# A second bank for the expert sums of even tiles, the rank behind the phase's jobs, and another order of GpSimd's scatters and sends

### What does this kernel compute?

```python
def gnn(x, adj, W, b, alpha):
    deg = adj.sum(-1)
    deg = where(deg != 0, deg, 1.0)
    d = deg ** -0.5
    a_plus = d[:, :, None] * adj * d[:, None, :] + max(alpha[0], 1e-10) * eye(N)
    h = einsum('bnm,bmf->bnf', a_plus, x)
    return einsum('bnf,pf->bnp', h, W) + b

def ffn(x, gamma, beta, Wr, br, W1, b1, W2, b2):
    xn = (x - mean(x)) * rsqrt(var(x) + 1e-5) * gamma + beta
    top_vals, top_idx = top_k(xn @ Wr + br, 2)              # 2 of 8 experts
    w_full = one_hot_weights(softmax(top_vals), top_idx)
    y = 0
    for e in range(8):                                     # 128 -> 256 -> 128
        h = gelu(xn @ W1[e] + b1[e])
        y = y + (h @ W2[e] + b2[e]) * w_full[..., e, None]
    return y

x = x + gnn(layernorm(x), adj, W, b, alpha)
x = x + ffn(layernorm(x), gamma, beta, Wr, br, W1, b1, W2, b2)
```

### Which lines change?

The second layer of even jobs writes to columns 256 to 511 of the bank `RB`, which the ranks also use, and that of odd jobs stays in `Y`. So the second layer of job j waits for the combine of job j - 2; that of an even job also waits until VectorE has read the last rank out of `RB`, and a rank waits for the combine of the last even job issued before it. The rank of a step moves on TensorE from between the early and the late slot of the fourth phase to behind both. On GpSimd the first four scatters of a step move from the head of the phase after it to the end of the fourth phase, the other four stay behind the norm's power, and the sends of phases 1, 2 and 3 go from 2, 3 and 3 to 3, 3 and 2.

```diff
@@ -227,6 +227,16 @@
 
         def per_graph(bank, lo, hi):
             return bank[:, :].rearrange("p (t w) -> p t w", w=2 * P)[:, :, lo:hi]
+
+        def Y_of(j):
+
+            return RB[:, 2 * P:4 * P] if j % 2 == 0 else Y[:, 0:2 * P]
+
+        def ranks_before(j):
+
+            k = phase_of.get(j + 1, KP + 4)
+            own = 1 if k % N == 3 and 7 <= k < KP + 4 else 0
+            return len([i for i in range(7, min(k, KP + 3) + 1) if i % N == 3]) - own
 
 
         def place_of(j):
@@ -499,19 +509,19 @@
             sent = 0
             for k in range(KP + 4):
                 s = (k - 7) // N
-                if k % N == 0 and s >= 0:
-                    scatter(s, range(SOON))
                 if k % N == 0 and k >= N:
                     norm_pow(k // N - 1)
                     if s >= 0:
                         scatter(s, range(SOON, T))
                 if k % N == 1 and k >= N and k // N + 1 < S:
                     degree_pow(k // N + 1)
-                for _ in range([0, 2, 3, 3][k % N]):
+                for _ in range([0, 3, 3, 2][k % N]):
                     if phase_of.get(sent + 2, KP + 4) < k:
                         send_out(sent)
                         sent += 1
-            scatter(S - 1, range(T))
+                if k % N == 3 and k >= 7:
+                    scatter((k - 7) // N, range(SOON))
+            scatter(S - 1, range(SOON, T))
             for j in range(sent, J):
                 send_out(j)
             for k in range(RING):
@@ -882,10 +892,10 @@
                     dve.wait_ge(o_ready, j)
                 if j >= NO:
                     dve.wait_ge(out_sent[j % RING], 16 * ((j - NO) // RING + 1))
-                nc.vector.scalar_tensor_tensor(o_part[:, :], Y[:, 0:P], xj[:, m, GLO:GLO + 1], xj[:, m, 0:P], ALU.mult, ALU.add) \
+                nc.vector.scalar_tensor_tensor(o_part[:, :], Y_of(j)[:, 0:P], xj[:, m, GLO:GLO + 1], xj[:, m, 0:P], ALU.mult, ALU.add) \
                     .then_inc(o_part_ready, 1)
                 dve.wait_ge(o_part_ready, j + 1)
-                nc.vector.scalar_tensor_tensor(o[:, k, :], Y[:, P:2 * P], xj[:, m, GHI:GHI + 1], o_part[:, :], ALU.mult, ALU.add) \
+                nc.vector.scalar_tensor_tensor(o[:, k, :], Y_of(j)[:, P:2 * P], xj[:, m, GHI:GHI + 1], o_part[:, :], ALU.mult, ALU.add) \
                     .then_inc(o_ready, 1)
 
             def close_job(j):
@@ -1034,7 +1044,7 @@
                                             u_s[:, k % 2, t, :], start=True, stop=True)
                 last.then_inc(c_ps, 1)
 
-            def rank(s):
+            def rank(s, even):
 
                 if s >= 1:
                     pe.wait_ge(run_ready, s)
@@ -1043,6 +1053,8 @@
                     pe.wait_ge(consts_ready, 2)
                     pe.wait_ge(run_zeroed, 1)
                     pe.wait_ge(b1_ready, 1)
+                if even >= 0:
+                    pe.wait_ge(o_ready, even + 1)
                 pe.wait_ge(hot_ready, s + 1)
                 blocks = RB[:, 0:(T + 1) * L].rearrange("p (t l) -> p t l", l=L)
                 nc.tensor.matmul(blocks, row0[:, :], run[:, None, :].broadcast_to([P, T + 1, L]), start=True, stop=False)
@@ -1073,16 +1085,19 @@
 
             def layer2(j):
                 pe.wait_ge(gelu_done, j + 1)
-                if j >= 1:
-                    pe.wait_ge(o_ready, j)
-                else:
+                if j >= 2:
+                    pe.wait_ge(o_ready, j - 1)
+                if j % 2 == 0:
+                    pe.wait_ge(place_ready, ranks_before(j))
+                    pe.wait_ge(run_ready, ranks_before(j))
+                if j == 0:
                     pe.wait_ge(b2_spread, 48)
                     pe.wait_ge(w2_loaded, 16)
                     pe.wait_ge(ones3_ready, 2)
-                nc.tensor.matmul(Y[:, 0:2 * P], ones3_bf[:, :], b2_of(j), start=True, stop=False)
+                nc.tensor.matmul(Y_of(j), ones3_bf[:, :], b2_of(j), start=True, stop=False)
                 for i in range(2):
                     for c in range(C):
-                        last = nc.tensor.matmul(Y[:, i * P:(i + 1) * P], h[:, j % 2, i, c, :], w2_of(j, i, c),
+                        last = nc.tensor.matmul(Y_of(j)[:, i * P:(i + 1) * P], h[:, j % 2, i, c, :], w2_of(j, i, c),
                                                 start=False, stop=(i == 1 and c == C - 1))
                 last.then_inc(y_ps, 1)
 
@@ -1123,10 +1138,10 @@
                     transposes(k + 1)
                 for j in slots[k][:1]:
                     job_slot(j)
-                if k % N == 3 and k >= 7:
-                    rank((k - 7) // N)
                 for j in slots[k][1:]:
                     job_slot(j)
+                if k % N == 3 and k >= 7:
+                    rank((k - 7) // N, max([j - 1 for i in range(k + 1) for j in slots[i] if j >= 1 and j % 2 == 1], default=-1))
                 if k == N - 1:
                     pe.wait_ge(w1_loaded, 16)
                     pe.wait_ge(cols_ready, 1)
```

### What did one profiled run look like?

The page is one execution under the profiler, slowest core; times in us unless marked ns, Lnnn a source line. Parts: engine busy times, 40 slices in busy tenths (PEclk is TensorE's granted clock), DMA queues, the critical chain, the costliest instruction groups (busy, mean ns, idle before and its releaser), DMA issues. The chain is left out here.

```text
span 548.3 us, 16020 instructions
## 1 busy us (share of the span) xinstructions
PE 475.1 (87%) x3834; PEld 444.9 (81%) x3834; DVE 376.6 (69%) x1912; ACT 386.8 (71%) x1635; POOL 361.1 (66%) x380
## 2 busy tenths in 40 slices
PE   5776666679899999999898998978989999999990
PEld 5755554568899999999898988978989999999980
DVE  3659788998899999989897796855444443444430
ACT  2668676579698898988787877744756666676650
POOL 1704888877868888887878887777764444444541
PEclk8779788879999999999999999988999999999995
DMA  8929633277999989897997959689799988888000
GB/s 223 255 59 213 174 110 97 73 253 212 365 342 313 350 242 358 261 362 242 317 295 239 346 151 359 200 296 331 246 281 282 277 252 250 262 249 255 13 3 7
DMA packets 113060, 129.07 MB, mean 235 GB/s; under 512 B 15730, under 2 KB 75537, under 8 KB 112968
## 3 DMA queue, kind: packets, MB, share of 16 engines
q1 hardware_dynamic: 103120, 110.30, 66.1%
q0 software_dynamic: 9088, 17.60, 9.0%
q10 hardware_dynamic: 760, 0.15, 0.1%
HBM read 105.97 MB, written 23.84 MB: 237 GB/s over the span
## 5 line engine op out<-in xcount | busy, mean ns | idle before, releaser
L446 POOL DMA_INDIRECT out_dram<-o,xj x156 | 154.5, 990 | 97.4 <-DVE o L888 67.8
L606 ACT ACTIVATE h<-H,wj 128x128 f32<-128x128 f32 x512 | 146.0, 370 | 52.6 <-PE H L1063 52.0
L438 POOL DMA_INDIRECT pair_lists<-x1e,row_no x128 | 125.0, 976 | 47.8 <-issue 32.3
L1063 PE MATMUL H<-xjT,wj 128*128 128x128 f32 x1024 | 137.0, 277 | 0.0
L1085 PE MATMUL Y<-wj,h 128*128 128x128 f32 x1024 | 136.5, 276 | 0.0
L1063 PEld LDWEIGHTS H<-xjT,wj 128*128 128x128 f32 x1024 | 126.2, 194 | 0.0
L1085 PEld LDWEIGHTS Y<-wj,h 128*128 128x128 f32 x1024 | 125.6, 193 | 0.4
L885 DVE SCALAR_TENSOR_TENSOR o_part<-Y,xj 128x128 f32<-128x128 f32 x156 | 54.5, 349 | 94.9 <-PE Y L1085 76.8
L572 ACT ACTIVATE squares<-x1e 128x128 f32<-128x128 f32 x128 | 50.7, 406 | 28.9 <-DVE x1e L734 28.9
L1023 PE MATMUL UB<-V,xT 128*128 128x146 f32 x256 | 47.8, 312 | 14.8 <-ACT xT L537 14.8
L888 DVE SCALAR_TENSOR_TENSOR o<-Y,xj,o_part 128x128 f32<-128x128 f32 x156 | 54.8, 351 | 5.5
(11 more groups left out here) (149 smaller groups left out, 766.5 us busy)
## 6 DMA issues: line engine op xcount, KB each, us to landing
wj<-w_table SPq DMA_DIRECT2D x256, 289.0 KB
xj<-pair_lists SPq DMA_DIRECT2D x156, 70.0 KB
xt<-in_x_dram SPq DMA_DIRECT2D x32, 256.0 KB, 6.2
at<-in_adj_dram SPq DMA_DIRECT2D x32, 256.0 KB, 6.2
out_dram<-o,xj POOLq DMA_INDIRECT x156
pair_lists<-x1e,row_no POOLq DMA_INDIRECT x128
pair_lists<-pad_rows SPq DMA_DIRECT2D x29, 70.0 KB, 4.5
W_raw<-in_L_ffn_W_dram SPq DMA_DIRECT2D x1, 1024.0 KB, 9.1
```

Source lines behind the costliest of these rows:

```text
L438: nc.gpsimd.indirect_dma_start(out=lists[:, :], out_offset=bass.IndirectOffsetOnAxis(ap=row_no[:, p, t:t + 1], axis=0), in_=x1e[:, p, t, : ...
L446: nc.gpsimd.indirect_dma_start(out=out_rows, out_offset=bass.IndirectOffsetOnAxis(ap=xj[:, j % NX, TOK:TOK + 1].bitcast(U32), axis=0), in_ ...
L606: last = nc.scalar.activation(h[:, j % 2, i, c, :], H[j % 2][:, n * P:(n + 1) * P], ACT.Gelu, bias=b1_of(j, i, c))
L1063: last = nc.tensor.matmul(H[j % 2][:, n * P:(n + 1) * P], w1_of(j, i, c), xjT[:, j % 2, :], start=True, stop=True)
```

### What were the times without the change?

| | |
|---|---|
| time, median of 3 runs | 548.84 us (548.42 to 550.4) |
| profiled execution | 550.01 us, its span 548.3 us |
| mean granted TensorE clock | 0.945 |
| TensorE (PE) busy | 475.1 us, 87% of the span |
| ScalarE (ACT) busy | 386.8 us, 71% |
| VectorE (DVE) busy | 376.6 us, 69% |
| GpSimd (POOL) busy | 361.1 us, 66%, 380 instructions |
| DMA, mean | 235 GB/s |

### Did it help?

The kernel now needs 0.68% less time.

| | before | after |
|---|---|---|
| time, median | 548.91 us (6 runs, 548.42 to 550.4) | 545.2 us (6 runs, 543.56 to 546.38) |
| ratio, 95% interval | | 0.9932 (0.9909 to 0.9956) |
| profiled execution | 550.01 us, span 548.3 | 544.48 us, span 542.8 |
| granted clock | 0.945 | 0.946 |
| PE, DVE, ACT, POOL busy, us | 475.1, 376.6, 386.8, 361.1 | 466.9, 373.4, 384.6, 361.0 |

The kernel is 3.7 us faster, 0.7%. (The two profiled executions lie 5.5 us apart, as one is in the upper and one in the lower half of its runs.) The following compares these two stretch by stretch. Each is one execution, so a difference of 1 us ahead of the last stretch need not come from the change.

What follows compares the result with a forecast made beforehand. From step 7 on GpSimd was taken to pace the kernel. The terms 2.0 (later rank), -2.3 (earlier TensorE waits) and -0.9 (last combine wait) summed to -1.2 us from 548.84 us; 548.0 us was taken, range 543.5 to 552.

Steps and rivals of the forecast that it cites:

- Its sum: Whole kernel: 2.0 for the rank, less 2.3 and 0.9 of TensorE's waits, gives -1.2 us from 548.84 us.
- GpSimd sets the pace of the full steps: From step 7 on: GpSimd paces the kernel at 25.18 us a step, with only 0.2 to 0.3 us between instructions.
- GpSimd's new order is the old one: GpSimd's program: the scatters' two places are neighbours, and eight sends still follow in a row, so the order is nearly unchanged.
- what TensorE gains ahead of the last fetches is lost again in VectorE's wait for them: End of the steady part: VectorE still waits 0.60 us at 398.47 for fetched rows, so TensorE's earlier gains are lost.
- TensorE is busy nearly throughout behind it: Behind VectorE's wait for the last fetched rows: TensorE is busy nearly throughout, so little waiting can be removed.
- the last wait, 0.9 us: End of the kernel: only TensorE's wait of 0.9 us for the last combine can go.
- GpSimd leaves slack for the later rank in the full steps: Full steps: the rank comes 2.0 us later, within GpSimd's slack; in step 14 it ends at 349.5, its scatter starts at 355.44.
- the forecast's way to 552 us: Nine steps: VectorE idles 0.4 us in each for the late rank, giving 552 us; slower had chance 0.20.
- The shift of GpSimd's chain at the start of the full steps: At 156.07 us GpSimd had no slack: the later rank moves its chain, against TensorE's waits that go before.
- +2.0 for the rank: At 156.07 us: the rank, one job slot later, moves GpSimd's chain by +2.0 us.
- -2.3 for waits that go: Ahead of 156.07 us: about 2.3 us of TensorE's waits go.
- The way to a faster kernel that the forecast named: Before the last jobs: short waits no longer lower the clock, gapless stretch starts 3 us earlier, 544.5 us; faster had chance 0.27.

### Why the forecast had the middle right and the size wrong

The forecast was 548.0 us, 0.9 below before, in a range of 543.5 to 552; the kernel takes 545.2 us, 3.7 less. Its sum (2.0 - 2.3 - 0.9 = -1.2 us) gives 547.6 us from the 548.84 us it started from; the step to 548.0 has no term. In what follows a job is a tile of 128 rows with its two experts, the combine is VectorE's weighting of the two experts' sums, and the full steps are those between 160 and 360 us, in which a step is 8 graphs with their jobs.

The main cause of the gain is a chain in the last stretch, behind the phases. With one bank for the experts' sums, the second layer of a job could start only when VectorE had combined the sums of the job before; the combine could start only when that second layer had ended. Around this chain a job took 2.086 us, where TensorE takes 2.005 us for its matmuls when it need not wait. The second bank opens the chain, and 56 jobs in a row gain 0.081 us each. With the old wait (for the combine of the job before) put back in this stretch alone, and both banks in use, the kernel took 549.03 us, as before; with the second bank in this stretch alone and all else as before it took 544.54 us, the whole gain.

- That GpSimd sets the pace of the full steps: right. A step took 25.18 us before and 25.16 us after, and with 1.63 us of extra work a step on GpSimd it took 26.73 us. TensorE's waits between 100 and 360 us only changed their place, at no cost or gain in the time of a step: 11.0 us for the combine went, 13.1 us for VectorE's scaled rows came. With both banks and the rank at its old place TensorE stood 12.6 us for the combine ahead of the ranks, and the kernel took 546.37 us.
- That GpSimd's new order is the old one: right. With this part of the change alone the kernel took 548.83 us against 548.86 us, and the order of GpSimd's instructions did not change at all. The fourth phase's end and the next phase's head are neighbours, and eight sends follow one another either way.
- That what TensorE gains ahead of the last fetches is lost again in VectorE's wait for them: as far as the two traces go, right. Behind the last scatter (at 386.58 us before, 386.24 after) VectorE waited for fetched rows 0.60 us before and 2.10 us after, and at 409.5 us, behind a later fetch for which both kernels waited, they were 0.05 us apart. The longer wait is in part the fetch itself: it was issued 0.26 us earlier, and its rows were there 0.81 us later (398.47 and 399.28 us).
- That TensorE is busy nearly throughout behind it, so that only the last wait, 0.9 us, can go: this is the step that failed, and the term that was mis-sized. The stretch gave 5.5 us in the profiled executions, of which the last wait is 0.7 and the chain, which the forecast did not have, 4.5. The forecast took an engine without a visible wait for an engine that sets its own pace. The trace of the kernel before would have told: in one job the combine ended at 443.85 us and the weights of the next second layer went in at 443.97 us, in every other job of the stretch the distance was 0.11 or 0.12 us as well, and the second layers were 2.08 to 2.09 us apart. The Trainium skill, "Perfetto Trace Analysis", section "DVE / Act Engine Instruction (TENSOR_ADD, Activation, etc)", says that the profiler reports the end when the writes are acknowledged and that the semaphore's update becomes visible to other engines only after that. The trace agrees, in that the 0.12 us between the two are shown neither as work of VectorE nor as a wait of TensorE.
- That GpSimd leaves slack for the later rank in the full steps: right for the kernel after, in which it waited for row numbers once between 156 and 388 us, for 0.3 us. But the slack hangs on the second bank, which the forecast did not say. With one bank the later rank cost 16.5 us: 565.33 us with the rank moved and GpSimd's new order, 548.83 us with the latter alone. The rank has a second reader beside GpSimd. With one bank VectorE stood 2.13 us for it in one step, did its counting of tiles late and combined late, and TensorE stood 1.97 us for the combine; that step took 26.80 us, and in all TensorE stood 16.1 us for combines between 100 and 360 us. With two banks it stood for none of them. So the later rank needs the second bank, though the second bank does not need the later rank.
- That VectorE's idling for the late rank would make the kernel slower, the forecast's way to 552 us at 0.4 us in each of nine steps: the idling came, and was larger. VectorE stood for the rank nine times, 16.3 us in all, 1.8 us each, and a step took 25.16 us all the same. The forecast had this wait at a quarter of its size, and gave it a cost in time where it had none.
- The shift of GpSimd's chain at the start of the full steps, forecast as +2.0 for the rank and -2.3 for waits that go: GpSimd's power for the norm, which follows the first four scatters of a step, started at 161.57 us before and at 161.32 us after, or -0.25 us. The sum fits, but the two terms were not measured apart, and the fit is luck in part. One rank earlier GpSimd waited 4.33 us for row numbers instead of 2.80, and at 156 us 0.30 us instead of 1.36. The kernel with GpSimd's part of the change alone, whose instructions are those of before, had only 0.47 us at that place. From its power for the norm near 101 us to the one near 160 us it took 58.4 us, the kernel before 59.4 and the kernel after 59.5. Against that other trace of the same instructions the chain moved by +1.1 us.
- The way to a faster kernel that the forecast named, 544.5 us by a better clock before the last jobs and a start of the gapless stretch 3 us earlier, did not happen. Between 360 and 388 us the granted clock was 0.88 in both kernels, and at 409.5 us, where the stretch starts, they were 0.05 us apart. That the time came within 0.7 us of that number is luck.

Why an even job must wait for the ranks' readers although it writes other columns: the Trainium skill, "PSUM — Partial Sum Buffer", section "PSUM bank collisions raise a hardware error", says that two engines may not use one bank on the same partitions at the same time, disjoint columns included. No run here tried it without. TensorE's list of waits after the change has none for the ranks' readers.

Three things are open. The first is the 0.024 us a job by which the kernel with both banks and the old wait was faster in the last stretch than the one with a single bank (2.062 against 2.086 us): 1.3 us over 56 jobs, and yet its time was that of before. The second is why the medians are 3.7 us apart when the last stretch alone gave 5.2 us in the traces (4.5 for the chain and 0.7 for the last wait); a cost of about 1 us ahead of the full steps, as told above, would explain most of it, but rests on one trace of each kernel. The third is whether the rank's new place gains the 1.2 us between the medians of 545.2 and 546.37 us.

### What carries over to other kernels?

Where an engine is shown fully busy, its busy time does not tell that it sets its own pace. Look whether another engine's result always ends the same short time ahead of the same instruction: a combine that ended 0.12 us ahead of the next weights in every job, with 2.08 us from one second layer to the next, was a closed chain through one buffer. A second buffer is worth most in the stretch where nothing else sets the pace; behind a full engine, here GpSimd with 25.2 us a step, the waits that were removed came back at another instruction. Before moving an instruction later, ask for all of its readers and what stands behind each of them in its engine's fixed order.

### What did the runs show of the hardware?

- A wait that cost 0.08 us a job left no trace in the profile's idle times: TensorE was shown busy 30.00 of 30 us with jobs of 2.086 us as well as with jobs of 2.005 us. The busy time of its weight loads did tell, 28.85 us of 30 before and 29.82 after.
- From the end of VectorE's combine to the load of the weights that waited for it 0.11 to 0.12 us passed, in all 55 cases between 412 and 526 us of the kernel before.
